# Group 0's y from PSUM by VectorE, x biased ahead by ScalarE, and copies in another order

## The diff under test

For group 0 alone, ScalarE adds the bias to x in place, in two halves, in the first stage. VectorE then computes y as ALPHA times the PSUM bank plus the biased x, in one pass for each item; ScalarE's eviction and GpSimd's addition of group 0 are gone, and the counts on `mixed` start with group 1. VectorE's small operations on scales move between these passes. On ScalarE, the copies of turned h of items 0 and 1 stand before the normalisation of items 2 and 3, the roots of the output's scale come after all four copies, and all evictions of `upper_out(0, ...)` follow. The two semaphores of adj's parts become one, which keeps its order. TensorE's order is the same.

```diff
--- before.py
+++ after.py
@@ -245,7 +245,7 @@
             sq_ready half_summed first_low ssum_ready nrm_ps nrm_in nrm_ready rinv_made rinv_ready spread_ps xn_ready xn_h_ready xn_l_ready gram_ps cross_out gram_full
             S_ready S_turned work_ready work_23_ready pick_steps need_ready most_ready var_ready deviation_ready more_steps0 more_steps1 rank_made A_ready
             w_in0 w_in1 w_in2 w_in3 magn_ready magn_x magn_all_ready magn_root scale_steps scale_ready
-            adj_h_ready adj_l_ready w_scaled wn_ps wn_h_ready wn_rest wn_out m_ps u_out vo_out vo_magn_ready vo_turned vo_root vo_steps w_h_ready w_l_ready vo_ps
+            adj_parts x_biased w_scaled wn_ps wn_h_ready wn_rest wn_out m_ps u_out vo_out vo_magn_ready vo_turned vo_root vo_steps w_h_ready w_l_ready vo_ps
             deg_ps deg_steps deg_in deg_root dinv_ready dinv_ps d_ready an_h_ready an_l_ready an_f
             col_exp col_steps
             x_in0 x_in1 x_h_ready x_l_ready xw_ps xw_h_ready xw_l_ready mix_ps mixed y_ready stats_ready
@@ -420,8 +420,8 @@
             for i in range(2):
                 pool.wait_ge(s["w_h_ready"], i + 1)
                 low(blocks(vo_l[i]), blocks(w_raw[2 + i]), blocks(vo_h[i]), 8, s["w_l_ready"])
-            pool.wait_ge(s["adj_h_ready"], 2)
-            pool.tensor_tensor(adj_l[:], adj_sb[:], adj_h[:], ALU.subtract).then_inc(s["adj_l_ready"], 1)
+            pool.wait_ge(s["adj_parts"], 2)
+            pool.tensor_tensor(adj_l[:], adj_sb[:], adj_h[:], ALU.subtract).then_inc(s["adj_parts"], 1)
             pool.wait_ge(s["x_h_ready"], GB)
             low(blocks(first_x_l), blocks(first_x), blocks(first_x_h), 8, s["x_l_ready"])
 
@@ -434,16 +434,13 @@
                 low(u_l[i], u_raw[i], u_h[i], BLOCKS // 2, s["w_l_ready"])
 
             def residual(g, slot, b):
-                pool.wait_ge(s["mixed"], g * GB + (b + 1))
+                wait(pool, s["mixed"], g * GB - GB + (b + 1))
                 pool.tensor_tensor(y[:, b, :], y[:, b, :], xg[slot][:, b, :], ALU.add).then_inc(s["y_ready"], 1)
 
-            pool.wait_ge(s["x_in0"], 16)
             def low_h(g, slot, b):
                 pool.wait_ge(s["hh_ready"], g * GB - GB + (b + 1))
                 pool.tensor_tensor(h_l[:, b, :], h[slot][:, b, :], h_h[:, b, :], ALU.subtract).then_inc(s["hl_ready"], 1)
 
-            for b in range(GB):
-                residual(0, 0, b)
             upper_low(1, 0)
             pool.wait_ge(s["w_h_ready"], 5)
             low(blocks(w3_l), blocks(vo_raw), blocks(w3_h), 8, s["w_l_ready"])
@@ -625,7 +622,7 @@
 
 
             def first_project(b):
-                pe.wait_ge(s["adj_l_ready"], 1)
+                pe.wait_ge(s["adj_parts"], 3)
                 pe.wait_ge(s["x_l_ready"], 1)
                 pe.wait_ge(s["S_ready"], 7)
                 project_x(0, b, first_x_h, first_x_l, first_bank[b])
@@ -741,7 +738,7 @@
                     if last_group:
                         pe.wait_ge(s["zl_l_ready"], g * GB + (b + 1))
                     else:
-                        pe.wait_ge(s["mixed"], g * GB + GB + (b + 1))
+                        pe.wait_ge(s["mixed"], g * GB + (b + 1))
                 for k in ks:
                     mm = three(pe, bank[b][:], hT_h[slot][:, k, b, :], hT_l[slot][:, k, b, :],
                                w3_h[:, k, :], w3_l[:, k, :], start=(k == 0), stop=(k == KB - 1))
@@ -1011,9 +1008,9 @@
             act.wait_ge(s["scale_ready"], 2)
             weight_high(0)
             weight_high(1)
-            act.activation(adj_sb[:], adj_sb[:], ACT.Copy, scale=up[:, 4:5]).then_inc(s["adj_h_ready"], 1)
-            act.wait_ge(s["adj_h_ready"], 1)
-            act.activation(adj_h[:], adj_sb[:], ACT.Copy).then_inc(s["adj_h_ready"], 1)
+            act.activation(adj_sb[:], adj_sb[:], ACT.Copy, scale=up[:, 4:5]).then_inc(s["adj_parts"], 1)
+            act.wait_ge(s["adj_parts"], 1)
+            act.activation(adj_h[:], adj_sb[:], ACT.Copy).then_inc(s["adj_parts"], 1)
 
             act.wait_ge(s["w_in2"], 32)
             act.activation(first_x, first_x, ACT.Copy, scale=up[:, 5:6]).then_inc(s["w_scaled"], 1)
@@ -1113,8 +1110,18 @@
             vo_out(1)
             vo_out(2)
             vo_out(3)
+
+
+            def x_biased(items):
+                act.activation(xg[0][:, items, :], xg[0][:, items, :], ACT.Identity,
+                               bias=bias_c[:]).then_inc(s["x_biased"], 1)
+
+            act.wait_ge(s["x_in0"], 16)
+            act.wait_ge(s["small_in"], 64)
+            x_biased(slice(0, HALF))
             for d in range(KB):
                 upper_out(1, d)
+            x_biased(slice(HALF, GB))
             act.wait_ge(s["deg_in"], 1)
             act.activation(deg_t[:], deg_m[:], ACT.Sqrt).then_inc(s["deg_root"], 1)
             turned_high(0, 0)
@@ -1242,27 +1249,23 @@
             act.wait_ge(s["small_in"], 64)
             act.activation(c1(T0), gate_c[:], ACT.Exp, scale=-1.0).then_inc(s["col_exp"], 1)
             act.activation(c1(T1), ls_c[:], ACT.Exp, scale=-2.0).then_inc(s["col_exp"], 1)
-            act.wait_ge(s["d_ready"], 1)
-            add_bias(0, 0)
-            add_bias(0, 1)
             turned_low(0, 2)
             turned_low(0, 3)
-            add_bias(0, 2)
             first_roots(0, 0)
             first_norm(0, 0, 0)
             first_norm(0, 0, 1)
-            add_bias(0, 3)
+            first_roots(0, 1)
+            hT_high(0)
+            hT_high(1)
+            first_norm(0, 0, 2)
+            first_norm(0, 0, 3)
+            hT_high(2)
+            hT_high(3)
             act.wait_ge(s["vo_steps"], 5)
             act.activation(vo_scale[:, 1:2], vo_scale[:, 0:1], ACT.Ln).then_inc(s["vo_root"], 1)
             act.wait_ge(s["vo_root"], 1)
             act.activation(vo_scale[:, 0:1], vo_scale[:, 1:2], ACT.Exp, scale=0.5).then_inc(s["vo_root"], 1)
-            first_roots(0, 1)
-            upper_out(0, 0)
-            first_norm(0, 0, 2)
-            first_norm(0, 0, 3)
-            for b in range(GB):
-                hT_high(b)
-            for d in range(1, KB):
+            for d in range(KB):
                 upper_out(0, d)
             upper_high(0)
             x_high(1, 1, 1, range(GB))
@@ -1589,27 +1592,6 @@
             dve.wait_ge(s["w_h_ready"], 3)
             dve.wait_ge(s["w_l_ready"], 2)
             dve.tensor_tensor(u_l[1], u_raw[1], u_h[1], ALU.subtract).then_inc(s["w_l_ready"], 1)
-
-            vt = s["vo_steps"]
-            dve.wait_ge(s["vo_turned"], 1)
-            dve.tensor_reduce(vo_top[:], bank[7][0:KB, 0:P], AX.X, ALU.max).then_inc(vt, 1)
-            dve.wait_ge(vt, 1)
-            dve.tensor_scalar(vo_top[:], vo_top[:], 1e-30, None, ALU.max).then_inc(vt, 1)
-            dve.wait_ge(vt, 2)
-            dve.tensor_scalar(vo_diag[:], ident[0:KB, 0:KB], vo_top[:], None, ALU.mult).then_inc(vt, 1)
-            dve.tensor_scalar(c1(CAP_C), pw[:, 0:1], Z_UNIT / ROW_EPS, None, ALU.mult).then_inc(cs, 1)
-            dve.scalar_tensor_tensor(c1(BETA_C), pw[:, 2:3], BETA, pw[:, 3:4], ALU.mult, ALU.mult).then_inc(cs, 1)
-            dve.scalar_tensor_tensor(c1(KAPPA), pw[:, 1:2], Z_UNIT * Z_UNIT, pw[:, 1:2], ALU.mult,
-                                     ALU.mult).then_inc(cs, 1)
-            dve.wait_ge(s["col_exp"], 2)
-            dve.wait_ge(cs, 4)
-            dve.tensor_tensor(c1(KAPPA), c1(KAPPA), c1(T1), ALU.mult).then_inc(cs, 1)
-            dve.tensor_scalar(c1(W_G), c1(T0), 1.0, None, ALU.add).then_inc(cs, 1)
-            dve.wait_ge(cs, 6)
-            dve.tensor_scalar(c1(HK), c1(KAPPA), -0.5, None, ALU.mult).then_inc(cs, 1)
-            dve.reciprocal(c1(W_L), c1(W_G)).then_inc(cs, 1)
-            dve.wait_ge(cs, 8)
-            dve.tensor_scalar(c1(W_G), c1(W_L), -1.0, 1.0, ALU.mult, ALU.add).then_inc(cs, 1)
 
             def newton(g, t, exped, steps, dst, per):
 
@@ -1824,19 +1806,49 @@
                 dve.tensor_tensor(hT_l[0][:, :, b, :], bank[b][:].rearrange("p (k n) -> p k n", k=KB),
                                   hT_h[0][:, :, b, :], ALU.subtract).then_inc(s["hT_l_ready"], 1)
 
+            def first_y(b):
+                dve.wait_ge(s["mix_ps"], b + 1)
+                dve.scalar_tensor_tensor(y[:, b, :], bank[b][:], c1(ALPHA_C), xg[0][:, b, :], ALU.mult,
+                                         ALU.add).then_inc(s["y_ready"], 1)
+
+            dve.wait_ge(s["d_ready"], 1)
+            dve.wait_ge(s["x_biased"], 2)
+            first_y(0)
+            first_y(1)
+            vs = s["vo_steps"]
+            dve.wait_ge(s["vo_turned"], 1)
+            dve.tensor_reduce(vo_top[:], bank[7][0:KB, 0:P], AX.X, ALU.max).then_inc(vs, 1)
+            dve.wait_ge(vs, 1)
+            dve.tensor_scalar(vo_top[:], vo_top[:], 1e-30, None, ALU.max).then_inc(vs, 1)
+            dve.wait_ge(vs, 2)
+            dve.tensor_scalar(vo_diag[:], ident[0:KB, 0:KB], vo_top[:], None, ALU.mult).then_inc(vs, 1)
             first_stats(0, 0)
             first_stats(0, 1)
             first_moments(0, 0)
```

(22 more changed lines are left out.)

## What the kernel has to compute

```python
# layer 0: A keeps the strongest 30% of the similarities of each node
An = dinv[:, None] * A * dinv[None, :]
xw = jnp.einsum('nbl,lo->nbo', xn, weight)            # weight is adj
out = jnp.einsum('sd,sbl->dbl', An, xw) + bias
...
x = _layernorm(x + _L0_gnn_ref(x, adj, L0_gnn_bias), axis=-1)   # y = x + out, h = layernorm(y)
x = _layernorm(x + _L1_gnn_ref(x, ...), axis=-1)
```

## Where the time went without the edit

| what | value |
|---|---|
| median of three runs | 957.14 us (956.38 to 957.51) |
| the profiled execution | 958.09 us, its span 956.4 us |
| mean granted TensorE clock | 0.991 of full speed |
| TensorE matmul busy | 915.4 us, 96% of the span |
| VectorE, ScalarE, GpSimd busy | 750.3 us, 535.0 us, 306.9 us |

### One profiled run, no edit

One profiled execution on the slowest core, in us unless ns is written; L12 is line 12 of the kernel. 1 busy time (PEld: TensorE's weight loads), 2 busy tenths in 40 slices (PEclk: granted clock), 3 DMA queues, 4 the chain that ended last, 5 costly groups with the idle time before them and its releaser, 6 DMA issues.

```text
span 956.4 us, 18776 instructions
## 1 busy us (share of the span) xinstructions
PE 915.4 (96%) x6800; PEld 537.2 (56%) x6800; DVE 750.3 (78%) x1696; ACT 535.0 (56%) x956; POOL 306.9 (32%) x390
## 2 busy tenths in 40 slices
PE   3999999989999999999999999999999999999993
PEld 3777796555555555556464646555555555555451
DVE  5787398768888888888787888888887878786766
ACT  6787656675646455555546464646373646463531
POOL 3777372235040404040505050505050504041410
PEclk9999999999999999999999999999999999999997
DMA  6454230110413232313141413232222323121211
GB/s 266 176 200 155 87 90 1 45 45 6 96 57 88 64 81 66 89 53 104 38 119 29 116 33 109 42 101 48 94 55 87 58 84 71 73 57 45 56 46 44
DMA packets 101704, 75.84 MB, mean 79 GB/s; under 512 B 80544, under 2 KB 80672, under 8 KB 99616
## 3 DMA queue, kind: packets, MB, share of 16 engines
q1 hardware_dynamic: 101664, 75.32, 27.1%
HBM read 38.86 MB, written 16.78 MB: 58 GB/s over the span
## 4 chain that ended last, share of the span: by engine, by line
issue 50%; PE 19%; POOL 13%; DVE 11%; ACT 4%; DMA 1%; POOLq 1%; DVEq 0%; ACTq 0%
POOL arena L438 6%; PE bank L530 2%; PE bank L264 2%; PE bank L266 2%; PE bank L265 2%; POOL arena L443 2%; PE bank L537 2%; PE bank L536 2%; POOL arena L477 2%; ACT arena L1149 1%; POOL rn_parts L460 1%; POOL part_rest L458 1%; DVE stats L1636 1%; PE bank L500 1%; PE pair L264 1%
## 5 line engine op out<-in xcount | busy, mean ns | idle before, releaser
L264 PE MATMUL bank<-arena 128*128 128x512 f16 (+2 forms) x1056 | 293.8, 302 | 6.1 <-DVE arena L1690 2.0
L266 PE MATMUL bank<-arena 128*128 128x512 f16 (+2 forms) x1056 | 293.3, 301 | 0.0
L265 PE MATMUL bank<-arena 128*128 128x512 f16 (+2 forms) x1056 | 293.3, 301 | 0.0
L264 PE MATMUL pair<-arena 128*128 128x512 f16 (+1 forms) x400 | 151.2, 378 | 0.0
L265 PE MATMUL pair<-arena 128*128 128x512 f16 (+1 forms) x400 | 150.9, 378 | 0.0
L266 PE MATMUL pair<-arena 128*128 128x512 f16 (+1 forms) x400 | 150.8, 378 | 0.0
L264 PEld LDWEIGHTS bank<-arena 128*128 128x128 f16 x1056 | 103.6, 98 | 67.4 <-DVE arena L1690 4.3
L266 PEld LDWEIGHTS bank<-arena 128*128 128x128 f16 x1056 | 103.8, 98 | 63.5 <-issue 0.8
L265 PEld LDWEIGHTS bank<-arena 128*128 128x128 f16 x1056 | 103.8, 98 | 54.7 <-issue 0.3
L460 POOL TENSOR_TENSOR sq_parts<-cf,zero 128x4 bf16<-128x4 f32 x16 | 3.4, 210 | 397.2 <-DVE cf L1739 397.2
L438 POOL TENSOR_TENSOR arena<-arena 128x512 f32<-128x512 f32 x64 | 81.1, 1268 | 60.0 <-ACT arena L1059 59.6
(11 more groups left out here) (337 smaller groups left out, 1930.0 us busy)
## 6 DMA issues: line engine op xcount, KB each, us to landing
arena<-in_x SPq DMA_DIRECT2D x33, 1024.0 KB, 5.5
out_dram<-arena SPq DMA_DIRECT2D x15, 1024.0 KB, 4.3
arena<-arena SPq DMA_TRANSPOSE x75, 3.2
arena<-in_w_grav_t SPq DMA_DIRECT2D x1, 1024.0 KB, 7.4
arena<-in_w_lang_t SPq DMA_DIRECT2D x1, 1024.0 KB, 5.2
arena<-in_w_v SPq DMA_DIRECT2D x1, 1024.0 KB, 8.0
arena<-in_w_o_t SPq DMA_DIRECT2D x1, 1024.0 KB, 9.2
out_dram<-arena SPq DMA_DIRECT2D x4, 256.0 KB, 2.4
```

Source lines behind the costliest of these rows:

```text
L264: pe.matmul(dst, ah, bh, start=start, stop=False)
L265: pe.matmul(dst, ah, bl, start=False, stop=False)
L266: return pe.matmul(dst, al, bh, start=False, stop=stop)
```

## A guess before measuring

TensorE was taken as the engine that everything feeds. Of 2.3 us from the removed pause and 1.6 us from the clock, 3.5 us survive at the projections: 957.1 - 3.5 = 953.6 us, range 952.5 to 955.5.

## On the chip

The edit hardly moved the run time (-0.22%).

The changed kernel takes 955.67 us (median of 12 runs, 953.90 to 958.05) against 957.68 us for the kernel before in the same comparison (12 runs, 956.24 to 959.95). The ratio is 0.9978, 95% interval 0.9970 to 0.9986: faster by 2.0 us, or 0.22%. The forecast was 3.5 us, and the time lies just above the forecast range.

What follows compares the result with a forecast made beforehand.

Steps and rivals of the forecast that it cites:

- Where the gain comes from: Group 0's chain before turning h's third item: without four ScalarE and four GpSimd passes, TensorE turns without pause, returning 2.3 us.
- The size at the projections: Start of group 1's projections: 3.5 us earlier, with TensorE's wait ahead growing from 0.9 to about 1.5 us.
- The clock term: Upper triangle's products after the old pause: the clock stays up instead of falling to 0.50, returning 1.6 us more.
- the rest of the kernel shifts unchanged: Everything behind group 1's projections: only moves earlier by the 3.5 us won there, 957.1 to 953.6 us.

## Looking back

### Why the prediction was wrong: the place of the change gave more than forecast, and the loop behind it gave part back

**Where the gain comes from was right.** The forecast said that VectorE's y out of PSUM takes ScalarE's late eviction and GpSimd's addition out of group 0's chain, so that TensorE no longer waits 2.17 us to turn the third item of h. TensorE turns it at 191.76 us instead of 194.13, without a pause. VectorE's pass took 0.75 us (forecast 0.7), the two bias passes on x took 1.13 and 1.14 us and fell into ScalarE's gaps without moving what follows, and the first body starts at 194.62 (forecast 194.8).

**The size at the projections was slightly under-forecast.** The forecast let 3.5 us survive to the start of group 1's projections; it is 4.0 us (206.51 to 202.51), because ScalarE reached its copy of the matrix at 195.34 and not at 195.8. The wait of TensorE ahead of them grew from 0.91 to 1.26 us (forecast 1.5) and no fall of the clock shows behind it: with it filled by additional matmuls the changed kernel took 955.43 us against 955.67, and 3 of 12 runs still had the lower mean clock.

**The clock term is right in one execution, not on average.** The 4.0 us contain about 1.5 us for a stretch at half clock (granted 0.50, 1.2 GHz) that followed the old pause (forecast 1.6); with that pause filled by additional matmuls the kernel before started the projections at 204.98 us instead of 206.51 and took 956.47 us instead of 957.54. But only 31 of 42 runs of the kernel before, for which each run's mean clock was recorded, had the lower mean clock (0.991 or 0.992) that goes with such a stretch. So the average gain at the projections is nearer to 3.6 us (4.0 less 11/42 of 1.5, an estimate). The run times do not show this split: the 31 runs have a median of 957.5 us and the other 11 one of 957.8 us, so the 1.5 us rest on the filled pause alone. The Trainium skill, "TensorE: Matmul & The Clock Gate", section "What's actually happening", says that the clock gate's window is free-running and does not reset when a kernel starts. The traces fit this: of two traces of the changed kernel one shows a fall to 0.50 behind the wait described next (2.45 us), and the other none (2.34 us).

**The step that failed is "the rest of the kernel shifts unchanged".** The rest was not unchanged. The change also rebased the counts on the semaphore `mixed`, inside the loop, and with the new counts TensorE executes 324 arithmetic instructions on registers instead of 360, and GpSimd 147 instead of 203. In the trace before, a fetch of 8 KB of code lies at 331.8 us and none falls on group 14; in the changed kernel the one at 331.8 us is missing and one lies at 899.2 us, between the packets of the DMA transpose that TensorE waits for in group 14. That transpose landed 3.7 to 3.9 us behind its issue instead of 3.2 to 3.3, in all four traces of kernels with the new counts, and in none of the four with the old ones. TensorE's wait for it grew from 1.85 us to 2.34 to 2.5 us. Behind the longer wait the clock fell to 0.50 in one of the traces, which cost 1.7 us; 10 of the 22 runs of the changed kernel show the lower mean clock. A second wait, near 339 us, of 0.3 to 0.6 us, stands in three of the four traces with the new counts, again with a code fetch on its transpose. As an estimate from the traces, group 14 gives back about 0.55 us always and 1.7 us in 10 of 22 runs, 1.3 us on average, and the wait near 339 us about 0.3 us more. The forecast put all of this at nothing.

**The test that shows it.** With the counts on `mixed` put back to start with group 0, and everything else of the change kept, the kernel took 954.20 us; with GpSimd's number of instructions put back too, 953.54 us. The ratios to the kernel before are 0.9965 (0.9951 to 0.9979) and 0.9959 (0.9945 to 0.9973), against 0.9978 (0.9970 to 0.9986) for the change as it was made. In both, the fetch is back near 322 to 327 us, the landing is 3.2 to 3.3 us, the wait 1.83 to 1.84 us, and none of 10 runs has the lower clock. The intervals overlap, with 5 runs each; the traces and the clocks carry the verdict more than the medians do. So the forecast gain of 3.5 us was about that of the change without its side effect on the loop (3.5 and 4.1 us measured), and the main cause of the missing 1.5 us is the moved code fetches and the clock that falls behind the wait that one of them lengthens. Another 0.5 us of the distance between 953.6 and 955.67 us is none of the change's: the kernel before took 957.68 us here and not the 957.1 that the forecast started from.

**Why a fetch and not another cause.** The eight traces of this case hold 600 DMA transposes. Every one of the 15 that took over 3.5 us to land has a code fetch that starts 0.6 to 2.4 us behind its issue, and no other transpose has one there; those without any fetch took 3.49 us at most. No run moved a fetch and nothing else, so the two links stand differently: that the new counts moved the fetches is shown by putting them back, while the step from a fetch to a late landing rests on this agreement.

The Trainium skill, "Runtime: NRT & Kernel Launch", section "Instruction fetch mechanics", says that each sequencer streams its code with a DMA queue of its own while it executes, and that crossing a block is mostly hidden. The traces show code arriving while the engines execute, 24 blocks of 16 KB on queue 8 and 16 of 8 KB on queue 14; that every engine has its own queue they do not show. Beside the second they show a cost elsewhere: a transpose on queue 1 landed 0.4 to 0.6 us later, at a place where TensorE waits for it.

**The two parts of the change.** With VectorE's y but ScalarE's old order of copies and evictions the kernel took 954.98 us, ratio 0.9973 (0.9963 to 0.9982), and its projections started 13.4 us after the first turn, against 13.6 us in the changed kernel and 17.5 us before. The gain is that of y. The new order of the copies contributes nothing that is clear of noise.

**What stays open.** Whose code the 8 KB fetch carries, as TensorE's and GpSimd's streams were put back together. Where the rest of the difference lies: the 12 runs of the changed kernel without the lower mean clock have a median of 955.0 us, still 1.4 us above the 953.6 us of the ten runs with the counts put back, and the two waits explain about 0.9 us of that. The lower clock was seen behind group 14's wait in one trace; that it lies there in the other runs is inferred. A landing of 5.1 us near 857 us, under a fetch of 16 KB, made TensorE wait 1.07 us in the first trace of the changed kernel; it came in four of the eight traces, with and without the change, so the 1.8 us which that trace gave back are partly chance.

### What to carry to other kernels

When a change also moves a semaphore's base or removes instructions, forecast it as a change of the loop as well: look at the one wait for a DMA that nothing covers, and at whether a code fetch can fall on it. TensorE's pauses of 2.17 and of 2.3 to 2.5 us had two prices here, their own length and, in a part of the executions, a half-clock stretch behind them worth 1.5 to 1.7 us; list the pauses of that size, and multiply the second price by the share of runs whose mean clock shows it. Comparing the distance between two fixed instructions in both traces shows in a minute whether a gain was made and later lost.

### What the runs showed of the hardware that was not expected

With a single code fetch of 8 KB (0.31 us for its packet) among its packets, a DMA transpose landed in 3.7 to 3.9 us instead of 3.3, in four traces of four. With one of 16 KB 2.0 us behind the issue another landed in 5.1 us, in four of four. A fetch that started less than 0.6 or more than 2.5 us behind the issue left the landing under 3.5 us. Fewer instructions in a loop made the kernel slower by an estimated 1.3 to 1.6 us, by where the fetches fell. With a pause of 1.85 us at group 14 none of 22 runs has the lower mean clock (12 of the kernel before with its 2.17 us pause filled, and 10 with the counts put back), while with 2.3 to 2.5 us there 16 of 46 runs have it.
